# First mixture of a four-stage kernel: each row multiplied by its two chosen experts only, after a sort

### Which function is being tuned?

```python
x = x + tanh(g_xattn[0]) * L0_xattn(layernorm(x), ctx, ctx)
x = x + tanh(g_ffn[0]) * L0_ffn(layernorm(x))       # the change acts here
x = x + tanh(g_xattn[1]) * L1_xattn(ctx, layernorm(x), mask)
x = x + tanh(g_ffn[1]) * L1_ffn(layernorm(x))

def L0_ffn(x):                                       # DIM 128, HIDDEN 256, 8 experts
    xn = rms_norm(x, norm_scale)
    scores_topk, idx = top_k(xn @ w_router.T, 2)
    weights = softmax(scores_topk)
    up = [xn @ w_up[e].T for e in idx]               # 512 wide each: u, gate
    h = u * silu(gate)
    down = [h @ w_down[e].T for e in idx]            # 128 wide each
    return sum(down * weights) + x
```

### What does the change do?

The first mixture no longer multiplies all pairs. During the first attention, after each four finished tiles, their rows are normed, turned and scored by the router; scores, choices, places and the expert of each unit come from a chain of 34 small DVE steps (`route_step`, not shown) for tiles 0 to 11 and again for tiles 12 to 31. Rows are written by indirect DMA, once for each of their two experts, to a buffer in the chip's main memory sorted by expert (zeroed at the start): tiles 0 to 11 in the last groups of the first attention, tiles 12 to 31 while the mixture works on the first part. The mixture then runs over 19 + 27 units of 256 sorted rows that have one expert each, in plain f32. Each unit loads its rows and its expert's up weights (a copy within on-chip memory), and stores its results to a second buffer. In the second attention the two result rows of each token are fetched back by indirect DMA and added with their weights, some groups ahead. The loops of both attentions are fully unrolled, and the last mixture keeps four buffers where it had six. In the diff below, lines that are removed are mostly left out.

```diff
+AHEAD = 4
+CHUNK_TILES = ((0, 12), (12, NT))
+ROWS = 2 * P
+CHUNK_UNITS = tuple((2 * P * (b - a)) // ROWS + E - 1 for a, b in CHUNK_TILES)
+UNITS0 = sum(CHUNK_UNITS)
+FIRST_UNIT = (0, CHUNK_UNITS[0])
+MOST_TILES = max(b - a for a, b in CHUNK_TILES)
+MOST_BLOCKS = MOST_TILES * P // ROWS
+QUAD = 4
...
+def normalise_quad(nc, act, v, j):
+
+    act.wait_ge(v.quad_normed, j + 1)
+    for n in range(QUAD * j, QUAD * (j + 1)):
+        last = nc.scalar.activation(v.xa[:, n, :], v.xb[:, n, :], ACT.Identity, scale=v.scales[:, 1, n:n + 1], bias=v.shifts[:, 1, n:n + 1])
+    last.then_inc(v.rows_normed, 1)
...
+def turn_quad(nc, pe, v, j, bank):
+
+    pe.wait_ge(v.rows_normed, j + 1)
+    for t in range(QUAD):
+        last = nc.tensor.transpose(bank[:, t * P:(t + 1) * P], v.xa[:, QUAD * j + t, :], v.ident[:])
+    last.then_inc(v.rows_turned, 1)
...
+def score_quad(nc, pe, v, j, bank):
+
+    pe.wait_ge(v.rows_t_copied, j + 1)
+    for t in range(QUAD):
+        last = nc.tensor.matmul(bank[:, t * E:(t + 1) * E], v.rows_t[:, t * P:(t + 1) * P], v.router0[:], start=True, stop=True)
+    last.then_inc(v.scored, 1)
...
+def scatter_row(nc, v, c, k):
+
+    n, slot = CHUNK_TILES[c][0] + k // 2, k % 2
+    nc.gpsimd.indirect_dma_start(out=v.sorted0[c], out_offset=bass.IndirectOffsetOnAxis(ap=v.place[:, slot, n:n + 1], axis=0), in_=v.xa[:, n, :],
+                                 in_offset=None).then_inc(v.scattered0[c], 16)
...
+def fetch(nc, v, g, k):
+
+    t, slot = k // 2, k % 2
+    n = GT * g + t
+    c = int(n >= CHUNK_TILES[1][0])
+    nc.gpsimd.indirect_dma_start(out=v.moe_rows[g % 2][:, t, slot, :], out_offset=None, in_=v.moe0[c],
+                                 in_offset=bass.IndirectOffsetOnAxis(ap=v.place[:, slot, n:n + 1], axis=0)).then_inc(v.fetched[g % 2], 16)
...
+def combine(nc, dve, v, g, part):
+
+    if part == 0:
+        dve.wait_ge(v.fetched[g % 2], 64 * (g // 2 + 1))
+    if part == 1:
+        dve.wait_ge(v.half_added, g + 1)
+    if part == 2:
+        dve.wait_ge(v.x2_ready, g + 1)
+    for t in range(GT):
+        n = GT * g + t
+        if part == 0:
+            last = nc.vector.scalar_tensor_tensor(v.xa[:, n, :], v.moe_rows[g % 2][:, t, 0, :], v.weight[:, 0, n:n + 1], v.xb[:, n, :], ALU.mult, ALU.add)
+        if part == 1:
+            last = nc.vector.scalar_tensor_tensor(v.xa[:, n, :], v.moe_rows[g % 2][:, t, 1, :], v.weight[:, 1, n:n + 1], v.xa[:, n, :], ALU.mult, ALU.add)
+        if part == 2:
+            last = nc.vector.bn_stats(v.stat6[:, n, :], v.xa[:, n, :])
+    last.then_inc((v.half_added, v.x2_ready, v.x2_stats)[part], 1)
...
+                        if k == 1 and there(g + 2) and (g in quad_at or g in (ROUTER_STEP, COUNT_STEP)):
+                            pe.wait_ge(xc_copied, g + 3)
+                        if k == 1 and g in quad_at:
+                            turn_quad(nc, pe, v, quad_at[g], ps_aux)
...
+                        if k == 0 and g in quad_at:
+                            normalise_quad(nc, act, v, quad_at[g])
+                        if k == 1 and g in quad_at:
+                            copy_quad(nc, act, v, quad_at[g], ps_aux)
...
+                routed_at = {(9, 0): range(0, 12), (9, 1): range(12, 16), (10, 0): range(17, 22), (10, 1): range(22, 27), (11, 0): range(27, 34)}
...
+                        if g + 1 in quad_at:
+                            j = quad_at[g + 1]
+                            if k == 0:
+                                pool.wait_ge(x1_stats, QUAD * (j + 1))
+                            for i in (range(0, 4), range(4, QUAD_STEPS))[k]:
+                                quad_norm_step(nc, pool, v, j, i)
+                        half = 2 * (g - 11) + k - 1
+                        if half == 0:
+                            pool.wait_ge(v.route, 30)
+                            pool.wait_ge(v.sorted0_cleared[0], 16)
+                        if half >= 0:
+                            for i in range(half * SCATTERS // HALVES, (half + 1) * SCATTERS // HALVES):
+                                scatter_row(nc, v, 0, i)
...
+                SCATTERS, HALVES = 2 * (CHUNK_TILES[0][1] - CHUNK_TILES[0][0]), 2 * (NG - 11) + 1
...
-                def up(c, e, bank, at):
-                    pair = (xn_h[:, c, :], xn_l[:, c, :])
...
-                        last = split_products(nc, bank[:, f], (up_h[:, e, cols], up_l[:, e, cols]), pair, True, True)
...
-                def step(c):
-                    for e in range(E):
-                        ahead = (c, e + 2) if e + 2 < E else (c + 1, e + 2 - E)
-                        if there(ahead[0]):
-                            gates(*ahead)
-                        if there(c):
-                            down(c, e)
...
+            @block.sync
+            def _(sp):
+                def load(u):
+                    for c in range(2):
+                        if u == FIRST_UNIT[c]:
+                            sp.wait_ge(v.scattered0[c], 32 * (CHUNK_TILES[c][1] - CHUNK_TILES[c][0]))
+                    if u >= SLOTS:
+                        sp.wait_ge(turned, u - SLOTS + 1)
+                    sp.dma_start(staged[u % SLOTS][:], unit_rows(v.sorted0, u)).then_inc(loaded[u % SLOTS], 16)
+                    if u >= SLOTS:
+                        sp.wait_ge(up_done, u - SLOTS + 1)
+                    col = sp.value_load(v.up_col[0:1, u:u + 1], min_val=0, max_val=(E - 1) * 2 * HID)
+                    sp.dma_start(own_up[u % SLOTS][:], up_w[:, bass.ds(col, 2 * HID)]).then_inc(loaded[u % SLOTS], 16)
+
+                for c in range(2):
+                    sp.wait_ge(v.sorted0_cleared[c], 16)
+                for u in range(SLOTS):
+                    load(u)
+                for u in range(UNITS0):
+                    sp.wait_ge(made_ready, u + 1)
+                    sp.dma_start(unit_rows(v.moe0, u), made[u % SLOTS][:]).then_inc(stored[u % SLOTS], 16)
+                    if u + SLOTS < UNITS0:
+                        load(u + SLOTS)
+                for i in range(SLOTS):
+                    sp.wait_ge(stored[i], 16 * units_in(i, UNITS0))
...
+                def turn(u):
+                    pe.wait_ge(loaded[u % SLOTS], 32 * (u // SLOTS + 1))
+                    if u:
+                        pe.wait_ge(xn_ready, u)
+                    for t in range(2):
+                        last = nc.tensor.transpose(ps_x[:, t * P:(t + 1) * P], staged[u % SLOTS][:, t], v.ident[:])
+                    last.then_inc(turned, 1)
+
+                def up(u, bank, at):
                     for f in range(2):
+                        last = nc.tensor.matmul(bank[:, f], own_up[u % SLOTS][:, at + f * P:at + (f + 1) * P], xn[u % 2][:], start=True, stop=True)
                     return last
 
+                def gates(u):
+                    pe.wait_ge(xn_ready, u + 1)
+                    if u >= 2:
+                        pe.wait_ge(gated_done, u - 1)
+                    up(u, ps_g[u % 2], HID).then_inc(gate_done, 1)
+
+                def values(u):
+                    if u >= 2:
+                        pe.wait_ge(hidden_done, u - 1)
+                    up(u, ps_u[u % 2], 0).then_inc(up_done, 1)
+
+                def down(u):
+                    pe.wait_ge(hidden_done, u + 1)
+                    if u >= 2:
+                        pe.wait_ge(made_ready, u - 1)
+                    flat = down_w[:].rearrange("p e f -> p (e f)")
+                    for t in range(2):
                         for f in range(2):
+                            last = nc.tensor.matmul(ps_d[u % 2][:, t * P:(t + 1) * P], hidden[u % 2][:, f, t * P:(t + 1) * P],
+                                                    flat[:, bass.ds(cols[u] + f * D, D)], start=f == 0, stop=f == 1)
                     last.then_inc(down_done, 1)
 
+                for u in range(-3, UNITS0):
+                    if u + 3 < UNITS0:
+                        turn(u + 3)
+                    if 0 <= u + 2 < UNITS0:
+                        gates(u + 2)
+                    if u + 3 < UNITS0:
+                        cols[u + 3] = pe.value_load(v.down_col[0:1, u + 3:u + 4], min_val=0, max_val=(E - 1) * HID)
+                    if 0 <= u:
+                        down(u)
+                        del cols[u]
+                    if 0 <= u + 2 < UNITS0:
+                        values(u + 2)
...
+                for u in range(-3, UNITS0):
+                    if u + 3 < UNITS0:
+                        act.wait_ge(turned, u + 4)
+                        if u + 1 >= 0:
+                            act.wait_ge(up_done, u + 2)
+                        nc.scalar.activation(xn[(u + 3) % 2][:], ps_x[:, 0:ROWS], ACT.Copy).then_inc(xn_ready, 1)
+                    if 0 <= u + 2 < UNITS0:
+                        act.wait_ge(gate_done, u + 3)
+                        if u >= 0:
+                            act.wait_ge(gated_done, u + 1)
+                        nc.scalar.activation(tanh_t[u % 2][:], ps_g[u % 2][:], ACT.Tanh, scale=0.5).then_inc(tanh_done, 1)
```

(164 more changed lines are left out.)

467 lines of the change are left out of this document (224 added, 243 removed).

### What does the profiler show before the change?

One profiled execution on the slowest core, in us unless ns is written; L12 is line 12 of the kernel. 1 busy time (PEld: TensorE's weight loads), 2 busy tenths in 40 slices (PEclk: granted clock), 3 DMA queues, 4 the chain that ended last, 5 costly groups with the idle time before them and its releaser, 6 DMA issues. The chain is left out here.

```text
span 1204.0 us, 28904 instructions
## 1 busy us (share of the span) xinstructions
PE 1104.1 (92%) x8089; PEld 998.5 (83%) x8089; DVE 894.4 (74%) x2447; ACT 737.2 (61%) x2215; POOL 613.7 (51%) x1369
## 2 busy tenths in 40 slices
PE   3898889699999999996899999999999999996497
PEld 2787777599999999996788889888898898885265
DVE  3899999578888888875677777787777787775322
ACT  3789898555555555544576777767777767775011
POOL 3667575355555555534444454555555555444255
PEclk9999999889999999998899999999999999999555
DMA  9200000000000000001000000000000000000242
GB/s 286 57 1 0 0 1 1 1 1 1 0 0 0 0 0 0 0 2 36 1 1 2 2 10 11 10 9 9 9 9 9 0 9 9 10 10 28 67 117 68
DMA packets 20051, 23.63 MB, mean 20 GB/s; under 512 B 3820, under 2 KB 15614, under 8 KB 19860
## 3 DMA queue, kind: packets, MB, share of 16 engines
q1 hardware_dynamic: 15764, 16.20, 4.7%
q0 software_dynamic: 2784, 6.33, 1.5%
q10 hardware_dynamic: 1440, 0.33, 0.1%
HBM read 15.47 MB, written 7.84 MB: 19 GB/s over the span
## 5 line engine op out<-in xcount | busy, mean ns | idle before, releaser
L1499 POOL TENSOR_TENSOR c_normed<-c_probs,c_recip 128x512 f32<-128x512 f32 x128 | 133.3, 1041 | 227.8 <-DVE c_recip L1367 160.8
L1319 ACT ACTIVATE c_probs<-c_ps_s,c_neg_max 128x128 f32<-128x128 f32 x512 | 181.9, 382 | 6.1 <-DVE c_neg_max L1372 6.1
L1306 ACT ACTIVATE c_y_h<-c_ps_y 128x512 fp32r<-128x512 f32 x128 | 76.5, 598 | 143.7 <-PE c_ps_y L49 143.6
L946 POOL TENSOR_TENSOR b_hidden<-b_gated,b_u_copy 128x256 f32<-128x256 f32 x128 | 93.9, 734 | 125.1 <-DVE b_gated L840 116.3
L1377 DVE TENSOR_TENSOR c_y_l<-c_ps_y,c_y_h 128x512 fp32r<-128x512 f32 x128 | 88.3, 690 | 75.0 <-ACT c_y_h L1306 75.0
L755 PE MATMUL b_ps_d<-b_down_w,b_hidden 128*128 128x128 f32 x1024 | 134.8, 274 | 0.6 <-DVE b_hidden L847 0.6
L1195 PE MATMUL c_ps_s<-c_kv_t,c_q_t 128*128 128x128 f32 x1024 | 135.0, 275 | 0.2 <-DVE c_q_t L1386 0.2
L1195 PEld LDWEIGHTS c_ps_s<-c_kv_t,c_q_t 128*128 128x128 f32 x1024 | 125.2, 191 | 0.4 <-DVE c_q_t L1386 0.4
L755 PEld LDWEIGHTS b_ps_d<-b_down_w,b_hidden 128*128 128x128 f32 x1024 | 124.7, 191 | 0.7 <-DVE b_hidden L847 0.7
L1319 ACT ACTIVATION_READ_ACCUMULATOR c_probs<-c_ps_s,c_neg_max 128x1 f32 x512 | 114.2, 223 | 0.0
L795 ACT ACTIVATE b_u_copy<-b_ps_u 128x256 f32<-128x256 f32 x128 | 49.0, 383 | 104.8 <-PE b_ps_u L49 91.9
(11 more groups left out here) (327 smaller groups left out, 3555.6 us busy)
## 6 DMA issues: line engine op xcount, KB each, us to landing
d_staged<-sorted_rows SPq DMA_DIRECT2D x39, 129.0 KB, 2.1
sorted_rows<-cw_guard SPq DMA_DIRECT2D x8, 129.0 KB, 3.4
w_down_raw<-in_L_ffn_w_down SPq DMA_DIRECT2D x1, 1024.0 KB
wkv_raw<-in_L_xattn_Wkv SPq DMA_DIRECT2D x1, 1024.0 KB, 8.5
out_tokens<-d_done,d_target POOLq DMA_INDIRECT x39, 2.4
xa<-in_x SPq DMA_DIRECT2D x1, 512.0 KB, 4.5
cx<-in_ctx SPq DMA_DIRECT2D x1, 512.0 KB, 6.2
wq_raw<-in_L_xattn_Wq SPq DMA_DIRECT2D x1, 512.0 KB, 6.3
```

Of the source, the lines that this page charges most:

```text
L946: nc.gpsimd.tensor_tensor(hidden[par][:, 1], gated[par][:, 1], u_copy[par][:], ALU.mult).then_inc(hidden1_done, 1)
L1319: last = nc.scalar.activation(probs[us % 2][:, i], ps_s[us % 2][:, i], ACT.Exp, bias=neg_max[us % 2][:, i:i + 1], accum_out=sums[us % 2][: ...
L1499: nc.gpsimd.tensor_tensor(normed[u1 % 2][:], probs[u1 % 2][:], recip[u1 % 2][:].unsqueeze(2).broadcast_to([P, 4, KEYS]), ALU.mult).then_in ...
```

### How fast was the old version?

| | |
|---|---|
| median of 3 runs | 1201.81 us (1200.11 to 1207.6) |
| the profiled execution | 1205.93 us, span 1204.0 us |
| mean granted TensorE clock | 0.948 of full speed |
| busy: PE, DVE, ACT, POOL | 1104.1, 894.4, 737.2, 613.7 us |

### What was expected?

It took the first mixture, bound by the tensor engine before, to be paced afterwards by each unit's serial copy, issue and landing of transfers; 1202 + 26 (mixture) + 35 (first attention) + 4 (second attention) = 1267 us, range 1170 to 1335.

### What happened to the run time?

The edit cost 10.1% of the run time.

The changed kernel takes 1326.28 us (median of 4 runs, 1319.83 to 1333.44), against 1203.45 us before; the ratio is 1.101, with a 95% interval from 1.0976 to 1.1045. The profiled execution spans 1318.1 us, 114.1 more than before, at a mean granted clock of 0.877 instead of 0.948.

The account below looks back on a forecast made before the run.

Parts of the forecast that it names:

- Direction and mechanism: Whole kernel: slower by over 1% (chance 0.68); mixture loads issued only after results are copied, so each unit pays in series.
- three terms of the sum: Additions to 1202 us: 26 us in the first mixture, 35 in the first attention, 4 in the second attention.
- The unit: First mixture: one unit's serial steps take about 6.5 us at full clock, about 8 with the clock fallen; 7.2 taken.
- the products up to the results: First mixture, each unit: turn, gates and down take 2.25 us, before the copy of the results.
- the three transfers together: First mixture, each unit: store, rows and the expert's 256 KB land together in 3.5 us; a 129 KB load alone 2.1.
- The clock: First mixture: waiting gaps lower the tensor engine's clock, as in the last stage (granted 0.55), giving about 8 us a unit.
- The mixture as a whole: First mixture: 46 units at 7.2 us take 331 us, 26 longer than the about 305 for 128 pairs.
- the term that was mis-sized: First attention, full on DVE and ACT: 35 us added by seven router passes and 24 scatters (1.63 us each, 39 us).
- the fetches of the second attention: Second attention: fetching the result rows is nearly hidden and adds 4 us.
- The strongest way to a gain: Mixture loads land in little over 2 us, clock high: 5 us a unit, kernel 1152 us; faster by over 1%: 0.26.

### Why was the prediction right, and where it was off?

The prediction said 1267 us, slower, with a range from 1170 to 1335; measured were 1326.28 us, 1.101 times the time before. Direction and mechanism hold. But it had 65 us added and 123 were: the time lies near the upper end of the range, because three terms of the sum were too small and one was left out.

**The main cause.** The change cuts the work of the first mixture from 128 pairs of 256 rows and an expert to 46 units, and wins nothing by it, because the queue that issues the transfers loads the rows and weights of unit u+4 only after it has stored the results of unit u, and the tensor engine wants them next. Each unit so pays its products, the copy of its results, three issues and a landing, in series: 7.38 us. This is shown: with the load alone moved ahead of the wait for the results, nothing added or left out, a unit takes 3.49 us and the kernel 1138.27 us, 188 less, and 0.943 of the time before. The same bytes, products and routing are then a gain of 5.7%; the order of one load is what makes the change lose 10.1%.

Of the 114.1 us by which the profiled execution grew, 36.6 lie in the mixture with the preparation that follows it, and 77.5 in the stages around. The latter are paid in either order (some 75 with the load moved ahead); only a mixture 141 us shorter than before, as it is then, pays for them.

**The unit.** The prediction put it at 6.5 us at full clock, 8 at a lower one, and took 7.2; it is 7.38. Its parts were right in kind. It gave 2.25 us to the products up to the results (turning the rows, the gates, the down product); they take 2.19 at the high level of the clock. From the copied results to the next turn it allowed the issue and 3.5 us for the three transfers together, as if their bytes set it. One unit shows 4.05: 1.75 go by until the last of the three, the weights' copy, is issued, and 2.3 until it has landed. So the landing was put too long, and the issue of three transfers one after another too short.

The Trainium skill, page "DMA: Bandwidth & Descriptors", section "Rules for kernel authors", says to issue a transfer early and to wait for it late, so that its fixed cost runs beside compute. The runs agree: the idle time of the tensor engine before it turns the rows fell from 149.9 to 34.7 us with the earlier issue.

**The clock.** With its waits the tensor engine was granted 0.77 of its full clock in the mixture, and without most of them 0.96. The work of one unit, from the turn to the end of the values, took 3.06 us at the high level (2.4 GHz, granted 1.00) and 5.81 at the low one (1.2 GHz, granted 0.51). So the wait costs twice: while it lasts, and in the products behind it.

The Trainium skill, page "TensorE: Matmul & The Clock Gate", section "HAM oscillation — how this bites in real kernels", describes a loop that waits for a transfer each time round and comes out of it at the lower clock. This case agrees, by the 0.77 beside 0.96.

**The mixture as a whole.** The prediction had it 26 us longer (331 for 46 units against 305); alone it is 34.7 us longer, and with the preparation of the second attention 36.6. Nearly all of the 8.7 us that were missing for the mixture alone are the units, which take 7.38 us each and not 7.2.

**The first attention: the term that was mis-sized.** The prediction added 35 us, mostly for 24 indirect scatters in its last groups, which it priced by their length on GpSimd, 39 us; the seven router passes (norms, normalising, turning and scoring of four tiles each) got no price of their own. The stage is 51.8 us longer, and the scatters are the smaller part. Without them alone it was 13.9 us shorter. Without the router's scoring alone it was 16.5 us shorter; without norms and normalising too, another 20.7. With passes and scatters both gone, 3.6 us of the 51.8 were left. These figures are from single executions; two executions with the same first attention differed by 3.1 us. The left-over is a net one: the stretch with the routing steps of the first tiles took 51.58 us against 42.55 before, the others less than before.

Where the time is lost is seen in the attention's 32 multiplications of its probabilities on GpSimd: the 8th starts as early as before (0.15 us later), the 16th 13.87 us later, the 24th 29.00, at 202.7 us, while the first scatter stands at 216.3, and the 32nd and last 41.91. So more than half of the loss is there before any scatter.

Missing room on the engines explains about half of it at most. DVE and ACT were nearly full in this stage (97.5 and 93.2 of 105 us busy), and from the 8th multiplication to the next stage, which takes 51.7 us more, DVE is busy 27.5 us more. But it is also idle 24.2 us more: the steps of a pass wait on each other across the engines, as where the tensor engine waits 1.97 us for a copy on ACT before it scores, and DVE then 1.49 us for the scores. How much of the loss each of the two makes was not tried; that both are there is read from the traces.

**A term that was left out.** The stage between attention and mixture grew from 9.7 to 25.1 us. The trace shows the chain of 34 small routing steps of the second part of the tiles there, on DVE, one behind another and with nothing beside it in the end: it runs from 292.4 to 306.9 us. It cannot start before the last tiles are scored, and the first loads follow it at 307.5. These loads are of the first part of the tiles, whose units had their experts at 206.8 us; by the program they wait because a stage ends for all engines together. The cost of the chain is read from the trace, not tried alone.

**What follows.** The prediction gave the fetches of the second attention 4 us; that attention and the last mixture together are 10.3 longer. By the trace some 2 of these lie in the second attention, 4 between it and the first load of the last mixture, and 4 inside that, where four buffers are in use instead of six and units wait for their rows now and then. Which of the changes makes these was not tried.

**The other side.** The strongest way to a gain that the prediction named, 5 us a unit at a high clock and 1152 us, is not what this order of transfers does. With the load moved ahead the kernel went further, to 3.49 us a unit and 1138.

### What carries over to other kernels?

Having several buffers is not prefetching: with four of them the load of a unit still came just in time to be waited for, because it stood behind a wait for results in the program of the queue that issues it. Write down, for each load, the last thing that its issuing engine waits for before it, and the next thing that the consumer does; if they are the same unit, the whole landing is on the path. And when work is hung into a stage whose engines are full and wait on one another, price it by the busy time that it adds to the fullest engine and by the chain that it lengthens, not by the length of the one instruction that is easiest to see.

### What did the runs show of the hardware?

The small power on GpSimd, used in the norms, costs by its elements far more than the other operations there: 1.67 us for 128x8 elements and 0.72 for 128x2, where sums and products of 128x4 and 128x8 take 0.20 us each. From the unrolled loops no cost was seen: without router passes and scatters, with all groups unrolled, the 8th to the 18th multiplication of the probabilities take 59.39 us, against 61.64 in the kernel before, where ten groups of the attention run in a loop. Indirect scatters issued back to back on GpSimd follow each other at 1.26 us where nothing holds them, 0.96 busy and 0.30 between.
